# A decoder layer on one core: three vector operations of the second stage given to ScalarE and GpSimd, two moved within VectorE's queue

## The chip, the cores and the metric

One NeuronCore of a Trainium2 chip runs the whole kernel in one launch. The metric is the device time in microseconds, from one execution to the next of the same program; the median of several executions is compared. A profile is one further execution taken by the hardware profiler.

## The reference, cut to what matters

The program computes one decoder layer on 16 sequences of 128 tokens with 256 features, in float32: a first attention with a gate, a cross attention to a context of the same size, and a feed-forward layer of 32 experts with a shared expert, each followed by a layer norm.

```python
x = _layernorm(x + attn(x))                      # first stage
x = _layernorm(x + xattn(x, ctx, ctx))           # second stage
x = _layernorm(x + ffn(x))                       # third stage, with the shared expert in the second

def _layernorm(x, eps=1e-05):
    m, v = mean(x), var(x)
    return (x - m) / sqrt(v + eps)

def xattn(query, key, value):                    # 16 heads of 16 features
    q, k, v = query @ Wq.T, key @ Wk.T, value @ Wv.T
    attn = softmax(q k^T / 4)
    return (attn v) @ Wo.T

def _route(tokens):                              # 4 groups of 8 experts
    scores = sigmoid(tokens @ router.T)
    # the two best groups by their two best scores, in them the four best experts
```

## The kernel before, in words

Every float32 operand of a matrix product is split into two float16 parts, a high one (a rounded copy) and a low one (the rest), and each product is three products of parts. ScalarE makes the high parts, VectorE or GpSimd the low ones by a subtraction.

The program has three stages. The second one, in `cross_attention`, is where the change lies. It runs a loop over steps i on every engine. Each engine has its own written-out list of functions for a step, each with the sequence it works on, as `mins(i - 3, 0)`: step i works on the minima of sequence i - 3 while the output projection is at sequence i - 5, so about eight sequences are in flight. An engine runs its instructions strictly in this order; waits on semaphores tie the engines together. A bank of PSUM is shared by several uses in a fixed turn (`ORDERS`); TensorE waits for the last reader of the bank's use before.

What one step holds, in the order in which data pass (names as in the code, lines of the kernel before):

- TensorE: `scores` (line 1812), `heads_back` (1863), `q_proj` and `k_proj`, `x2_T`, `ao_T` (1871, the transpose of the attention's output ao), `logits` (1894), `counts`, `v_proj`, `mins_T` (1821), `out_proj`, `x1_T` (1778), `scores_T`, and at the end of the stage the shared expert (`sh_in`, `sh_out`).
- VectorE: `mins` (1523, four reductions of the scores), `rsx_` and `ao_` (1577, 1583), `xq_low`, `min_parts` (1530 and 1532, two halves of the minima for the transpose `mins_T`), `xk_low`, `aT_low`, in every second step `places` and `weights`, in the other steps `scores_`, then `x1T_low` (1551), `st` (1591 and 1594, the layer norm's mean and variance), `groups` (from 1615), `c_low` (1563, the context's low part), `x2` (1600, the normalised rows into xs), in every second step `slots_` and `payload` (with wpick, 1685 and 1688) or `picks` and `chosen`, and `we_low` (1570, low parts of two pieces of the experts' weights). Then the next step's `mins`.
- ScalarE: `xq_high`, `xk_high`, `x2T_` (hT, 1468), `aT_high`, `we_high` for the first three pieces of the experts' weights (1412), `minT_`, `x1T_high` (1406), `c_high` (1400), the four exponentials `exps` (1444), `oT_`, `xhl_high` (1463, high part of the normalised rows), `we_high` for the last two pieces (1412).
- GpSimd: two indirect DMAs (1380) that scatter rows to the experts, `we_low` for the first three pieces (1356), `pow_` (1364 and 1366, the variance to the power of -0.5), `xhl_low` (1371), two more indirect DMAs.
- SP issues the loads: the context, the experts' two parts (each when the low parts of the one before are made), and the copies of rows for the scatter.

`x2` has two readers besides the next layer: bank XWO comes free for `q_proj` when it is done (`x2_ready`), and `xhl_high` reads xs. The context's parts are made for sequences 2 to 15 in the second stage, x1T (line 1406) for sequences 3 to 15.

Of the kernel before, what the change touches and what calls it, by code (L numbers as in the profile page):

```python
# [9 lines left out]
ALU = mybir.AluOpType  # L10
ACT = mybir.ActivationFunctionType
# [4 lines left out]
P = 128  # L16
D = 256
KT = D // P
NB = 16
# [32 lines left out]
FRONT, FRONT_X = 2, 3  # L52
# [31 lines left out]
def wait(eng, sem, value):  # L84

    if not isinstance(value, int) or value > 0:
        eng.wait_ge(sem, value)


def live(n, count=NB):  # L90
    return 0 <= n < count
# [1091 lines left out]
def cross_attention(nc, c, ctx_t, experts, consts, rbias_d, out):  # L1183
# [8 lines left out]
    with ExitStack() as st:  # L1192
        def s2(name, shape, dt=F32):
            return st.enter_context(nc.sbuf_tensor(name, shape, dt))
# [7 lines left out]
        xmv = s2("xmv", [P, 2, 2])  # L1202
        xvar = s2("xvar", [P, 2, 1])
        xrstd = s2("xrstd", [P, 2, 1])

        o_bank, shared_banks = banks[4], banks[0:4] + banks[5:8]
        o_heads = o_bank[:].rearrange("p (h d) -> p h d", h=NH)
# [66 lines left out]
        min_hi_r, min_lo_r, xpv_ps = sem("min_hi_r"), sem("min_lo_r"), sem("xpv_ps")  # L1274
        xo_ps, xpv_rec, xpv_rd = sem("xo_ps"), sem("xpv_rec"), sem("xpv_rd")
        aThi_r = sem("aThi_r")
        xln_stat, xln_mv, xln_var, xln_rstd = sem("xln_stat"), sem("xln_mv"), sem("xln_var"), sem("xln_rstd")
        xhl_hi, xhl_lo = sem("xhl_hi"), sem("xhl_lo")
        spread = [sem(f"spread{k}") for k in range(RR)]
        score_step, group_step, pick_step, mask_step, weight_step = (sem(f"{name}_step") for name in ("score", "group", "pick", "mask", "weight"))  # L1280
# [35 lines left out]
        with nc.Block() as block:  # L1316
# [29 lines left out]
            @block.gpsimd  # L1346
            def _(pool):
                for t, v in ((gsum[:, :, NGRP:], PAD), (grep[:], PAD), (cand[:, :, NE:], PAD), (crep[:], PAD)):
                    pool.memset(t, v).then_inc(ones_set, 1)

                def we_low(n):
                    if live(n):
                        k = 0
                        for j, piece in enumerate(PIECES[k]):
                            pool.wait_ge(we_hi_done[k], len(PIECES[k]) * n + j + 1)
                            pool.tensor_tensor(pair(shared.we_lo, piece, n), arrived(piece), pair(shared.we_hi, piece, n), ALU.subtract  # L1356
                                               ).then_inc(we_lo_done[k], 1)

                def pow_(n):
                    if live(n):  # L1360
                        s = n % 2
                        pool.wait_ge(xln_mv, n + 1)
                        wait(pool, x2_ready, n - 1)
                        pool.tensor_scalar(xvar[:, s], xmv[:, s, 1:2], LN_EPS, None, ALU.add).then_inc(xln_var, 1)
                        pool.wait_ge(xln_var, n + 1)
                        pool.tensor_tensor(xrstd[:, s], xvar[:, s], neghalf[:], ALU.pow).then_inc(xln_rstd, 1)

                def xhl_low(n):
                    if live(n):
                        pool.wait_ge(xhl_hi, n + 1)  # L1370
                        pool.tensor_tensor(xhl[:, n % 4, 1], xs[:, n], xhl[:, n % 4, 0], ALU.subtract).then_inc(xhl_lo, 1)

                def scatter(n, k):
                    if live(n):
                        q = n % RR
                        if k == 0:
                            pool.wait_ge(spread[q], 16 * (n // RR + 1))
                            pool.wait_ge(slot_step, SLOT_STEPS * (n // 2 + 1))
                            pool.wait_ge(pay_step, PAY_STEPS * (n // 2 + 1))
                        pool.indirect_dma_start(shared.x_rows, bass.IndirectOffsetOnAxis(ap=slot_ix[:, n, k:k + 1], axis=0),  # L1380
                                                rows4[:, q, k], None).then_inc(shared.scattered[q], 16)

                for i in range(NB + 10):
                    scatter(i - 10, 2)
                    scatter(i - 10, 3)
                    we_low(i - 4)
                    pow_(i - 5)
                    xhl_low(i - 5)
                    scatter(i - 9, 0)
                    scatter(i - 9, 1)  # L1390
                layer.on_gpsimd(pool)

            @block.scalar
            def _(act):
# [51 lines left out]
                def oT_(n):  # L1446
                    if live(n):
                        act.wait_ge(xpv_ps, 4 * (n + 1))
                        wait(act, xo_ps, n)
                        act.activation(oT[:], room["OT"][:], ACT.Copy).then_inc(emptied["OT"], 1)  # L1450

                def aT_high(n):
                    if live(n):
                        act.wait_ge(filled["XT2"], n + 1)
                        wait(act, filled["XWO"], n - 1)
                        act.activation(aT[:, n % 2, 0], features("XT2"), ACT.Copy).then_inc(aThi_r, 1)

                def xhl_high(n):
                    if live(n):
                        act.wait_ge(x2_ready, n + 1)  # L1460
                        wait(act, filled["TX"], n - 3)
                        wait(act, spread[(n - 4) % RR], 16 * ((n - 4) // RR + 1))
                        act.activation(xhl[:, n % 4, 0], xs[:, n], ACT.Copy).then_inc(xhl_hi, 1)
# [25 lines left out]
                for i in range(NB + 11):  # L1489
                    sh_high(i - FIRST_SH - 1)  # L1490
                    xq_high(i - 2)
                    xk_high(i - 2)
                    x2T_(i - 6)
                    aT_high(i - 5)
                    logits_exp(i - 6)
                    we_high(i - 4, 0)
                    xv_(i - 3)
                    minT_(i - 3)
                    x1T_high(i)
                    c_high(i - 1)  # L1500
                    exps(i - 3, 0)
                    exps(i - 3, 1)
                    exps(i - 3, 2)
                    exps(i - 3, 3)
                    oT_(i - 4)
                    xhl_high(i - 5)
                    we_high(i - 6, 1)
                    sh_gate(i - FIRST_SH, 0)
                    sh_gate(i - FIRST_SH, 1)
# [3 lines left out]
            def _(dve):  # L1513
# [5 lines left out]
                def mins(n, g):  # L1519
                    if live(n):  # L1520
                        dve.wait_ge(xsc_ps[g], n + 1)
                        wait(dve, min_lo_r, n - 1)
                        dve.tensor_reduce(mnx[:, n % 2, g], sc_bank[g][:].rearrange("p (h k) -> p h k", h=GH), AX_X, ALU.min).then_inc(xmn_r[g], 1)  # L1523
# [31 lines left out]
                        dve.wait_ge(aThi_r, n + 1)  # L1555
                        dve.tensor_tensor(aT[:, n % 2, 1], features("XT2"), aT[:, n % 2, 0], ALU.subtract).then_inc(emptied["XT2"], 1)

                def c_low(n):
                    if FRONT <= n < NB:
                        dve.wait_ge(chi_r, n + 1)  # L1560
                        wait(dve, filled["XPK"], n - 1)
                        wait(dve, filled["XPV"], n - 1)
                        dve.tensor_tensor(c_lo[:, n % 2], cst[:, n % 2], c_hi[:, n % 2], ALU.subtract).then_inc(clo_r, 1)

                def we_low(n):
                    if live(n):
                        k = 1
# [18 lines left out]
                def st(n):  # L1586
                    if live(n):
# [4 lines left out]
                        dve.wait_ge(xln_stat, n + 1)  # L1592
                        wait(dve, x2_ready, n - 1)
                        dve.bn_aggr(xmv[:, s], xstats[:, s]).then_inc(xln_mv, 1)

                def x2(n):
                    if live(n):
                        s = n % 2
                        dve.wait_ge(xln_rstd, n + 1)
                        dve.tensor_scalar(xs[:, n], room["XWO"][:, 0:D], xmv[:, s, 0:1], xrstd[:, s], ALU.subtract, ALU.mult).then_inc(x2_ready, 1)  # L1600

                def scores_(n):
                    if pair_done(n):
# [106 lines left out]
                for i in range(NB + 11):  # L1710
                    sh_mult(i - FIRST_SH - 1, 0)
                    sh_mult(i - FIRST_SH - 1, 1)
                    mins(i - 3, 0)
                    mins(i - 3, 1)
                    mins(i - 3, 2)
                    mins(i - 3, 3)
                    rsx_(i - 5)
                    ao_(i - 5)
                    xq_low(i - 2)
                    min_parts(i - 3)  # L1720
                    xk_low(i - 2)
                    aT_low(i - 5)
                    places(i - 7)
                    weights(i - 7)
                    if i == NB + 6:
                        dve.tensor_scalar(shared.fill_row[:], shared.count[:], -1.0, None, ALU.add).then_inc(shared.fill_r, 1)
                    sh_low(i - FIRST_SH - 1)
                    scores_(i - 6)
                    x1T_low(i)
                    st(i - 5)  # L1730
                    groups(i - 6)
                    c_low(i - 1)
                    x2(i - 5)
                    slots_(i - 7)
                    payload(i - 7)
                    picks(i - 6)
                    chosen(i - 6)
                    we_low(i - 6)
                    sh_add(i - FIRST_SH - 1)
                    if i == NB + 7:  # L1740
                        layer.count_tiles(dve)
                    if i == NB + 8:
                        layer.add_up_tiles(dve)
                    if i == NB + 9:
                        layer.tables(dve)
# [629 lines left out]
```

## Time and profile before

| | |
|---|---|
| Median of 3 runs | 721.22 us (719.08 to 724.6) |
| Profiled execution | 721.2 us, span 719.4 us |
| TensorE busy, matmul and weight load | 592.2 us (82%), 494.3 us (69%) |
| VectorE (DVE) busy | 522.8 us (73%) |
| ScalarE (ACT) busy | 475.0 us (66%) |
| GpSimd (POOL) busy | 463.1 us (64%) |
| Mean granted TensorE clock | 0.928 of full speed |
| Experts' weights, DMA from issue to landing | 3.4 us (median of 32) |

The span is the time from the first to the last instruction of the profiled execution; what lies around it is 1.8 us. The granted clock has two levels, 1.00 (2.4 GHz) and 0.50 (1.2 GHz); a value between them is a mean over a stretch that had both. In the rows, PE is TensorE's matmul, PEld its weight load, DVE VectorE, ACT ScalarE, POOL GpSimd. What stands in brackets behind an instruction is how long its engine was idle before it and which instruction ended that wait.

### The profile page before, as it was taken

What the parts mean: (1) busy time and instruction counts of PE and PEld (TensorE: products, weight loads), DVE (VectorE), ACT (ScalarE), POOL (GpSimd) and SP (SyncE); (2) the same over time, 40 slices, a digit from 0 to 9 for tenths busy, and PEclk for the clock granted to TensorE, in tenths of its full rate; (3) what the DMA queues carried; (4) which work ended last, traced back from release to release, by engine and by line L of the source; (5) the groups of instructions that cost most, each with busy time, mean ns of one, the idle gap of its engine ahead of it and who ended that gap; (6) DMA issues with size and microseconds to landing.
All of it is one profiled execution on the core that took longest, in us unless ns stands there. A gap on an engine that the chain in (4) does not pass through costs nothing.

```text
span 719.4 us, 24572 instructions
## 1 busy us (share of the span) xinstructions
PE 592.2 (82%) x8258; PEld 494.3 (69%) x8258; DVE 522.8 (73%) x2097; ACT 475.0 (66%) x1309; POOL 463.1 (64%) x592
## 2 busy tenths in 40 slices
PE   1799999999999756787787787887658999999393
PEld 1578898898888545565565665666558998889172
DVE  2988998998888424568878978777747776677274
ACT  3789999998999633665656555675327776776022
POOL 4667899999999871232454654555733777777574
PEclk9999999999999985998988987898899999999787
DMA  9320000001000001222445545352677656673394
GB/s 292 112 55 2 3 3 3 2 17 39 17 3 2 2 2 45 82 72 87 138 119 160 153 129 156 108 176 86 210 223 213 182 150 210 179 203 105 110 327 153
DMA packets 53641, 77.81 MB, mean 108 GB/s; under 512 B 8456, under 2 KB 42512, under 8 KB 52880
## 3 DMA queue, kind: packets, MB, share of 16 engines
q1 hardware_dynamic: 42768, 56.50, 27.1%
q0 software_dynamic: 7632, 16.87, 6.5%
q10 hardware_dynamic: 3120, 2.88, 1.2%
q8 instruction: 69, 1.13, 0.7%
q14 instruction: 52, 0.43, 0.2%
HBM read 48.62 MB, written 27.49 MB: 106 GB/s over the span
## 4 chain that ended last, share of the span: by engine, by line
PE 32%; DVE 11%; issue 7%; ACT 5%; POOL 2%; SPq 2%; DMA 1%; DVEq 0%; ACTq 0%; POOLq 0%
PE bank L1763 6%; PE bank L2279 6%; PE bank L2308 4%; DVE mnx L1523 3%; PE bank L2297 2%; PE bank L1916 2%; PE bank L1812 2%; PE bank L2248 2%; PE bank L1835 2%; ACT pT L1444 2%; PE bank L1878 1%; SPq L1313 1%; PE bank L1863 1%; PE bank L2289 1%; PE bank L1853 1%
## 5 line engine op out<-in xcount | busy, mean ns | idle before, releaser
L2090 POOL DMA_INDIRECT y_rows<-front,ix x95 | 93.9, 988 | 52.0 <-DVE ix L2194 24.9
L566 ACT ACTIVATE sc<-sc,mn 128x128 f32<-128x128 f32 x256 | 82.5, 415 | 3.1 <-DVE mn L785 3.1
L1380 POOL DMA_INDIRECT x_rows<-rows,slot_ix x64 | 64.9, 1013 | 19.4 <-issue 17.7
L2115 ACT ACTIVATE gT<-bank 128x512 f16<-128x512 f16 x95 | 56.4, 595 | 26.5 <-DVE eh_lo L2198 22.3
L1356 POOL TENSOR_TENSOR we_lo<-east,we_hi 128x256 f16<-128x256 f32 x48 | 31.4, 680 | 58.3 <-ACT we_hi L1412 58.3
L785 DVE CUSTOM_DVE_ANT_0 sc<-bank,rel 128x128 f32<-128x128 f32 x256 | 57.5, 286 | 0.8 <-issue 0.5
L1523 DVE TENSOR_REDUCE mnx<-bank 128x4 f32<-128x512 f32 x64 | 39.6, 681 | 10.2 <-PE bank L1812 10.2
L794 DVE TENSOR_TENSOR pT_lo<-bank,pT_hi 128x512 f16<-128x512 f32 x64 | 43.1, 675 | 5.3 <-ACT pT_hi L573 5.1
L1444 ACT ACTIVATE pT<-bank 128x512 f32<-128x512 f32 x64 | 34.7, 594 | 13.6 <-PE bank L1838 11.9
L2190 DVE COPY front<-bank 128x256 f32<-128x256 f32 x63 | 26.8, 425 | 22.9 <-PE bank L2308 21.9
L969 PE MATMUL bank<-hT,w_hi 128*128 128x128 f16 x384 | 41.3, 221 | 1.2 <-POOL hT L376 0.9
L573 ACT ACTIVATE pT_hi<-bank 128x512 f16<-128x512 f32 x64 | 38.5, 603 | 4.4 <-PE bank L928 4.1
L928 PE MATMUL bank<-ident,sc 128*128 128x128 f32 x256 | 39.4, 277 | 1.1 <-DVE k_lo L775 1.1
L2279 PE MATMUL bank<-we_hi,gT 128*128 x252 | 37.8, 273 | 1.5 <-ACT gT L2115 1.2
L2297 PE MATMUL bank<-ident,hT 128*128 128x128 f16 x380 | 36.6, 219 | 2.2 <-DMA hT<-x_rows 1.7
L1812 PE MATMUL bank<-front 32*128 32x256 f16 x384 | 17.8, 330 | 24.3 <-ACT pT L1444 18.9
L1763 PE MATMUL bank<-w_hi,front 128*128 128x256 f16 x120 | 23.9, 296 | 11.6 <-DVE front L1702 11.6
L952 PE MATMUL bank<-w_hi,hT 128*128 128x256 f16 (+1 forms) x128 | 31.8, 331 | 1.1 <-DVE vloc L744 0.8
L2137 ACT ACTIVATE fin<-bank,fshift,frstd 128x256 f32<-128x256 f32 x16 | 9.0, 565 | 34.9 <-DVE fshift L2237 26.6
L1412 ACT ACTIVATE we_hi<-east 128x256 f16<-128x256 f32 (+1 forms) x80 | 31.4, 457 | 0.0
L1812 PEld LDWEIGHTS bank<-front 32*128 32x128 f16 x384 | 11.5, 108 | 28.7 <-issue 28.0
L1835 PE MATMUL bank<-front 32*128 32x128 f16 x768 | 30.5, 229 | 0.6 <-ACT minT L1438 0.6
(317 smaller groups left out, 2354.4 us busy)
## 6 DMA issues: line engine op xcount, KB each, us to landing
east<-in_experts SPq DMA_DIRECT2D x32, 384.0 KB, 3.4
hT<-x_rows SPq DMA_DIRECT2D x95, 129.0 KB, 2.8
rows<-xhl SPq DMA_DIRECT2D x16, 512.0 KB, 4.6
hT<-y_rows SPq DMA_DIRECT2D x16, 512.0 KB, 5.4
x_rows<-pad_block SPq DMA_DIRECT2D x32, 129.0 KB, 2.8
wst<-in_wcat SPq DMA_DIRECT2D x8, 256.0 KB, 7.1
front<-in_ctx_t SPq DMA_DIRECT2D x16, 128.0 KB, 3.7
out<-fin ACTq DMA_DIRECT2D x16, 128.0 KB, 5.0
```

What stands on the lines that cost most here:

```text
L566: done = act.activation(sc[:, g, j], sc[:, g, j], ACT.Exp, bias=mn[:, n % 2, g, j:j + 1], scale=-1.0)
L785: dve.tensor_tensor_reduce(out=sc[:, g, j], in0=sc_bank[g][:, j * P:(j + 1) * P], in1=rel[:, g, j], scale=-1.0, scalar=-NEG, op0=ALU.add, ...
L1380: pool.indirect_dma_start(shared.x_rows, bass.IndirectOffsetOnAxis(ap=slot_ix[:, n, k:k + 1], axis=0), rows4[:, q, k], None).then_inc(shar ...
L1444: act.activation(pT[:, g], scT_bank[g][:].rearrange("p (h q) -> p h q", h=GH), ACT.Exp, scale=-1.0).then_inc(xp_r[g], 1)
L1523: dve.tensor_reduce(mnx[:, n % 2, g], sc_bank[g][:].rearrange("p (h k) -> p h k", h=GH), AX_X, ALU.min).then_inc(xmn_r[g], 1)
L1763: last = pe.matmul(room[u][:, m * width:(m + 1) * width], lhs(x_, k, m), rhs(y_, k, m), start=first and t == 0, stop=t == 5)
L1812: done = pe.matmul(sc_bank[j][:, m * 2 * P:(m + 1) * 2 * P], qq[r, s, m], kk[r, s, m].rearrange("p b t -> p (b t)"), start=t == 0, stop=t ...
L1835: pe.matmul(scT_bank[j][:, at], kk[r, s, m, b], qq[r, s, m], start=t == 0, stop=False)
L2090: pool.indirect_dma_start(c.y_rows, bass.IndirectOffsetOnAxis(ap=ix[:, n % IX], axis=0), yo[:, n % YO], None, bounds_check=NDEST - 1, oob_ ...
L2115: act.activation(gT[:, n % U], GT_BANK[n % len(GT_BANK)], ACT.Copy).then_inc(gt_r, 1)
L2279: done = pe.matmul(GU_BANK[n % len(GU_BANK)][:, 0:2 * EI].rearrange("p (m w) -> p m w", m=2), gT[:, n % U, x_, k], E[y_][k][:, :, bass.ds( ...
L2297: done = pe.transpose(GT_BANK[n % len(GT_BANK)][:, part, k], xg.bitcast(F16)[:, n % G, (part * KT + k) * P:(part * KT + k + 1) * P], c.ide ...
```

## The change

Three pieces of work change their engine and two their place in VectorE's list. `c_low` goes from VectorE to GpSimd, to a place ahead of `we_low` and `pow_`. `x2` goes from VectorE, where it subtracted the mean and multiplied, to ScalarE as one activation (scale 1/sigma, bias -mean/sigma) between `oT_` and `xhl_high`; the bias is a new small operation on GpSimd, xshift, behind the pow. On VectorE `min_parts` goes directly behind `mins`, and `groups` ahead of `st`. TensorE's and SP's lists stay as they are.

```diff
             @block.gpsimd
+                def c_low(n):
+                    if FRONT <= n < NB:
+                        pool.wait_ge(chi_r, n + 1)
+                        wait(pool, filled["XPK"], n - 1)
+                        wait(pool, filled["XPV"], n - 1)
+                        pool.tensor_tensor(c_lo[:, n % 2], cst[:, n % 2], c_hi[:, n % 2], ALU.subtract).then_inc(clo_r, 1)
...
                 def pow_(n):
...
                         pool.tensor_tensor(xrstd[:, s], xvar[:, s], neghalf[:], ALU.pow).then_inc(xln_rstd, 1)
+                        pool.wait_ge(xln_rstd, n + 1)
+                        pool.tensor_scalar(xshift[:, s], xmv[:, s, 0:1], xrstd[:, s], -1.0, ALU.mult, ALU.mult).then_inc(xln_shift, 1)
...
                     scatter(i - 10, 3)
+                    c_low(i - 1)
                     we_low(i - 4)
                     pow_(i - 5)
             @block.scalar
+                def x2(n):
+                    if live(n):
+                        s = n % 2
+                        act.wait_ge(xln_shift, n + 1)
+                        act.activation(xs[:, n], room["XWO"][:, 0:D], ACT.Identity, scale=xrstd[:, s], bias=xshift[:, s]).then_inc(x2_ready, 1)
...
                     oT_(i - 4)
+                    x2(i - 5)
                     xhl_high(i - 5)
                     we_high(i - 6, 1)
             @block.vector
-                def c_low(n):
-                    if FRONT <= n < NB:
-                        dve.wait_ge(chi_r, n + 1)
...
-                        dve.tensor_tensor(c_lo[:, n % 2], cst[:, n % 2], c_hi[:, n % 2], ALU.subtract).then_inc(clo_r, 1)
...
-                def x2(n):
-                    if live(n):
-                        s = n % 2
-                        dve.wait_ge(xln_rstd, n + 1)
-                        dve.tensor_scalar(xs[:, n], room["XWO"][:, 0:D], xmv[:, s, 0:1], xrstd[:, s], ALU.subtract, ALU.mult).then_inc(x2_ready, 1)
...
                     mins(i - 3, 3)
+                    min_parts(i - 3)
                     rsx_(i - 5)
                     ao_(i - 5)
                     xq_low(i - 2)
-                    min_parts(i - 3)
...
                     x1T_low(i)
+                    groups(i - 6)
                     st(i - 5)
-                    groups(i - 6)
-                    c_low(i - 1)
-                    x2(i - 5)
                     slots_(i - 7)
```

GpSimd's queue through one step in the middle of the stage, before: three subtractions for the experts' low parts, the pow, the low part of xhl, and the four scatters that come before the next step's.

```order
L1356 TENSOR_TENSOR we_lo<-east,we_hi 128x256 x3
L1364 TENSOR_SCALAR xvar<-xmv 128x1
L1366 TENSOR_TENSOR xrstd<-xvar,neghalf 128x1
L1371 TENSOR_TENSOR xhl<-xs,xhl 128x256
L1380 DMA x_rows<-rows,slot_ix 69760x258 x4
```

GpSimd's queue through the same step of the changed kernel (its lines are numbered some 10 higher; front is the tile that holds the context and its parts).

```order
L1357 TENSOR_TENSOR front<-front 128x256
L1364 TENSOR_TENSOR we_lo<-east,we_hi 128x256 x3
L1372 TENSOR_SCALAR xvar<-xmv 128x1
L1374 TENSOR_TENSOR xrstd<-xvar,neghalf 128x1
L1376 TENSOR_SCALAR xshift<-xmv,xrstd 128x1
L1381 TENSOR_TENSOR xhl<-xs,xhl 128x256
L1390 DMA x_rows<-rows,slot_ix 69760x258 x4
```

The context's low part now stands first and the bias of the layer norm behind the pow; all that stands behind them in the step comes after them.

ScalarE's queue from the end of a step into the next one, before: context's high part, the exponentials, oT, the high part of xhl, the last two pieces of the experts' weights, and the next step's xq.

```order
L1400 ACTIVATE front<-front 128x256
L1444 ACTIVATE pT<-bank 128x512 x4
L1450 ACTIVATE oT<-bank 128x512
L1463 ACTIVATE xhl<-xs 128x256
L1412 ACTIVATE we_hi<-east 128x256
L1412 ACTIVATE we_hi<-east 128x2x256
L1425 ACTIVATE front<-bank 128x256
```

The same place of the changed kernel.

```order
L1411 ACTIVATE front<-front 128x256
L1455 ACTIVATE pT<-bank 128x512 x4
L1461 ACTIVATE oT<-bank 128x512
L1473 ACTIVATE xs<-bank,xshift,xrstd 128x256
L1480 ACTIVATE xhl<-xs 128x256
L1423 ACTIVATE we_hi<-east 128x256
L1423 ACTIVATE we_hi<-east 128x2x256
L1436 ACTIVATE front<-bank 128x256
```

The normalised rows stand between oT and xhl, ahead of the experts' last two pieces and of the next step's xq.

## Rows read from the trace of the kernel before

**Rows 1.** By stretch: length, busy PE, PEld, DVE, ACT, POOL, granted TensorE clock, DMA.

```profile
387.70:391.00 3.30, 3.17 (x17) 2.16 (x19) 1.68 (x7) 0.75 (x3) 1.37 (x3) 0.50 0.26 51
...
394.50:397.80 3.30, 3.30 (x40) 2.79 (x32) 3.23 (x9) 1.32 (x4) 2.24 (x3) 0.50 0.07 6
...
397.90:403.50 5.60, 5.19 (x69) 3.59 (x69) 4.95 (x14) 3.65 (x11) 4.33 (x6) 1.00 0.58 187
```

**Rows 2.** The chain of waits through one pair of steps: start, us, what.

```profile
376.24 0.39 ACT front L1406
...
378.75 0.42 DVE front L1563
...
379.18 0.46 DVE xs L1600
...
382.57 2.48 DVE mnx L1523 x4
...
403.56 0.39 ACT front L1406
```

**Rows 3.** Timeline of the long turn: start, us, engine, line, operation, [idle before, releaser].

```profile
374.29 1.93 POOL L1356 TENSOR_TENSOR we_lo<-east,we_hi 128x256 f16<-128x256 f32 x3 [0.67 <-ACT we_hi L1412]
...
376.52 0.41 ACT L1400 ACTIVATE front<-front 128x256 f16<-128x256 f32 x1
...
377.79 0.23 POOL L1364 TENSOR_SCALAR xvar<-xmv 128x1 f32<-128x1 f32 x1 [1.57 <-DVE xmv L1594]
...
378.10 0.57 POOL L1366 TENSOR_TENSOR xrstd<-xvar,neghalf 128x1 f32<-128x1 f32 x1
...
379.82 0.43 ACT L1463 ACTIVATE xhl<-xs 128x256 f16<-128x256 f32 x1
...
380.13 0.94 ACT L1412 ACTIVATE we_hi<-east 128x256 f16<-128x256 f32 x2
...
381.64 1.02 DVE L1570 TENSOR_TENSOR we_lo<-east,we_hi 128x256 f16<-128x256 f32 x2
...
385.25 0.42 DVE L1583 TENSOR_TENSOR ao<-bank,rsx 128x256 f32<-128x256 f32 x1
...
385.82 0.41 PE L1871 MATMUL bank<-ident,ao 128*128 128x128 f32 x2 [2.11 <-DVE ao L1583]
...
385.93 0.17 DVE L1530 CAST min_hl<-mnx 128x16 bf16<-128x16 f32 x1
...
386.22 0.87 DVE L1539 SCALAR_TENSOR_TENSOR front<-bank,par,front 128x256 f16<-128x256 f32 x2
```

**Rows 4.** Timeline of the short turn, the same columns.

```profile
390.87 0.39 ACT L1406 ACTIVATE front<-bank 128x256 f16<-128x256 f32 x1 [2.43 <-PE bank L1778]
...
394.35 1.41 PE L1812 MATMUL bank<-front 32*128 32x256 f16 x24 [1.36 <-ACT pT L1444]
...
396.70 2.48 DVE L1523 TENSOR_REDUCE mnx<-bank 128x4 f32<-128x512 f32 x4
...
399.95 0.41 PE L1871 MATMUL bank<-ident,ao 128*128 128x128 f32 x2
...
400.69 0.20 PE L1894 MATMUL bank<-w_hi,hT 128*128 128x32 f16 x2 [0.33 <-ACT hT L1468]
```

**Rows 5.** Timeline of a later step, where DVE did wait for ACT.

```profile
450.59 0.94 ACT L1412 ACTIVATE we_hi<-east 128x256 f16<-128x256 f32 x2
...
451.05 1.30 DVE L1570 TENSOR_TENSOR we_lo<-east,we_hi 128x256 f16<-128x256 f32 x2 [1.76 <-ACT we_hi L1412]
```

**Rows 6.** Single lines of the code: count, ns min/median/max, first and last start.

```profile
L2137 ACT ACTIVATE fin<-bank,fshift,frstd x16: 564/564/567, 687.6 to 711.3; 128x256 f32<-128x256 f32 x16
...
L1406 ACT ACTIVATE front<-bank x13: 384/384/385, 275.5 to 430.9; 128x256 f16<-128x256 f32 x13
```

**Rows 7.** Timeline of the short turn, where a VectorE and a GpSimd operation meet.

```profile
394.91 0.42 DVE L1688 TENSOR_TENSOR wpick<-wpick,wt 128x256 f32<-128x256 f32 x1
...
395.07 0.80 POOL L1371 TENSOR_TENSOR xhl<-xs,xhl 128x256 f16<-128x256 f32 x1 [1.65 <-ACT xhl L1463]
```

More of the change, by code:

```diff
@@ L1204, in cross_attention @@
         xrstd = s2("xrstd", [P, 2, 1])
+        xshift = s2("xshift", [P, 2, 1])
         o_bank, shared_banks = banks[4], banks[0:4] + banks[5:8]
@@ L1276, in cross_attention @@
         aThi_r = sem("aThi_r")
-        xln_stat, xln_mv, xln_var, xln_rstd = sem("xln_stat"), sem("xln_mv"), sem("xln_var"), sem("xln_rstd")
+        xln_stat, xln_mv, xln_var, xln_rstd, xln_shift = sem("xln_stat"), sem("xln_mv"), sem("xln_var"), sem("xln_rstd"), sem("xln_shift")
         xhl_hi, xhl_lo = sem("xhl_hi"), sem("xhl_lo")
@@ L1556, in aT_low @@
                         dve.tensor_tensor(aT[:, n % 2, 1], features("XT2"), aT[:, n % 2, 0], ALU.subtract).then_inc(emptied["XT2"], 1)
-                def c_low(n):
-                    if FRONT <= n < NB:
-                        dve.wait_ge(chi_r, n + 1)
-                        wait(dve, filled["XPK"], n - 1)
-                        wait(dve, filled["XPV"], n - 1)
-                        dve.tensor_tensor(c_lo[:, n % 2], cst[:, n % 2], c_hi[:, n % 2], ALU.subtract).then_inc(clo_r, 1)
                 def we_low(n):
```

## The prediction, made before the changed kernel ran

> **What bounds the kernel now.** I read the page first: no engine is busy over 82% of the span, and its slices from about 290 to 510 us, the second stage, are loosely filled on every engine. So I read the chain of waits for that stage, then the timeline along the chain, then busy time and granted clock by stretch.
>
> In the chain the stage repeats in pairs of steps. I cut each step at the moment ScalarE starts the high half of x1T (code line 1406). A long turn runs from 376.24 to 390.87 us, 14.63 us [rows 2, 4], and a short one from 390.87 to 403.56, 12.69 us [rows 2, 4]; a pair is 27.32 us. The long turn is a VectorE chain: after a layer norm's statistics stand c_low (0.42) and x2 (0.46) [rows 2], then the expert picks, the low halves of the experts' second part (line 1570), and only at 382.57 the four minima [rows 2]. TensorE stands idle for 2.11 us until ao is there at 385.82 [rows 3]. The short turn is led by TensorE and ScalarE: at ao's transpose (399.95) TensorE arrives without idling, and the logits then wait 0.33 us for hT [rows 4].
>
> The clock belongs to this. In the long turn's end the granted clock was 0.50 (387.70 to 391.00), the 1.2 GHz level, behind the 2.11 us of idling; again 0.50 from 394.50, behind 1.36 us of idling ahead of 394.35; from 397.90 to 403.50 it was 1.00, the 2.4 GHz level [rows 1, 3, 4].
>
> **The change, part by part.** Taken alone, the edits to VectorE look like a gain: c_low and x2 leave, 0.42 + 0.46 = 0.88 us per pair on the chain [rows 2], and the picks no longer wait for the normalised rows. groups in front of st only exchanges two pieces of one queue. min_parts behind the minima puts ao 0.29 us later (385.93 to 386.22, the slot that the pair holds now [rows 3]).
>
> But the work that leaves goes into two strict queues, and what is queued behind it matters. On GpSimd, c_low stands ahead of we_low, the pow of the variance and xhl_low. It waits for c_high, which ScalarE starts 0.28 us behind x1T's high half and ends 0.69 us behind it (376.52 + 0.41 - 376.24 [rows 3]). Now we_low is over at 376.22 [rows 3], before c_high even begins, and pow only waits for the statistics. Afterwards we_low waits too. On ScalarE, x2 stands ahead of xhl_high and of the second part of we_high, and line 1570 on VectorE waits for that part, with the next minima behind it. So there is a new chain. I take its durations from rows, counted from the start of line 1406 (0):
>
> - c_high ends at 0.69. A handover between engines is taken at 0.09, a little above the 0.08 between xvar's end and xrstd's start [rows 3]. c_low on GpSimd is not shown; the nearest row is we_low, the same operation in the same shape, 1.93 us for three [rows 3], so 0.64: 0.78 to 1.42. From below, VectorE's 0.42 bounds it, from above the 0.80 of xhl_low where it meets VectorE [rows 7].
> - we_low three times, 1.93: to 3.35. The statistics, moved behind groups, are there by about 2.6 to 3.2, so they are hidden by we_low.
> - xvar and xrstd: 377.79 to 378.67 [rows 3], 0.88: to 4.23. xshift, a new operation on 128x1, is priced by xvar (0.23) with a gap of 0.08: to 4.54. At nothing, or at xrstd's 0.57, it would be 0.3 less or more.
> - x2 on ScalarE: the same form (Identity, scale and bias per row, PSUM to SBUF, 128x256) stands in the last stage at 0.564 us [rows 6]. With the handover it runs from 4.63 to 5.19.
> - xhl_high from about 5.29; the second part of we_high starts 0.31 behind it (379.82 to 380.13 [rows 3]): 5.60.
> - Where VectorE waited for this part already, its low halves ended 1.76 us behind ScalarE's start (450.59 to 451.05 + 1.30 [rows 5]): 7.36. The minima start 0.09 before that end is recorded: 7.27.
>
> Before, the minima started at 382.57 - 376.24 = 6.33 in the long turn and 396.70 - 390.87 = 5.83 in the short one [rows 3, 4]. So the 0.88 is not gained: VectorE now waits for ScalarE in both.
>
> - From the minima to the end of ao it was 385.25 + 0.42 - 382.57 = 3.10 us [rows 2, 3], with min_parts 3.39: 10.66. TensorE's transpose follows 0.15 later: 10.81. Before: 385.82 - 376.24 = 9.58 and 399.95 - 390.87 = 9.08 [rows 3, 4]. That is +1.23 and +1.73.
> - From there to the next x1T the long turn needs 390.87 - 385.82 = 5.05 as now, the short one 403.56 - 399.95 = 3.61 without the 0.33 of waiting for hT, which is then early: 3.28.
>
> New turns: 15.86 and 14.09, a pair 29.95, +2.63 us. TensorE's q_proj also waits for x2 (bank XWO), 0.7 us in the long turn; that is covered, as TensorE would idle 1.8 to 2.6 us ahead of ao anyway. Without that cover it would cost the 0.7. The experts' loads that SP issues behind we_low start up to 5 us later than now; they land in 3.4 us, and ScalarE reads them only behind ao's transpose, about 8 us after the issue, so I count nothing.
>
> One place shows a cost between VectorE and GpSimd: xhl_low, a subtraction of we_low's shape, takes 0.80 us where wpick (line 1688, both inputs in SBUF) starts just ahead of it [rows 7], against we_low's 0.64. In the short turn two wpick operations would now meet we_low on GpSimd, which is on the chain: 2 x 0.16 = 0.3, so a pair costs +2.95. The Trainium skill ("SBUF — State Buffer", section "SBUF: two separate sides") says that a VectorE operation with two SBUF inputs and a GpSimd operation that reads SBUF exclude each other for the whole instruction, whichever starts first. By that rule each meeting could cost up to wpick's whole duration, some 0.8 per pair in place of 0.3, an estimate that would add 2 us to the total.
>
> **The sum.** Line 1406 runs 13 times, the last at 430.9 [rows 6]. The new chain is complete from the step of x1T 6 on: one short turn, four pairs, and the long turn behind the last x1T up to its ao. 1.4 + 0.3 (the first, with its collisions) + 4 x 2.95 + 1.2 = 14.7. At the ends only q_proj waits before that step, and in the last four ScalarE carries 0.56 more ahead of the shared expert and VectorE 0.46 less, and so 4 x 0.46 = 2 less to 4 x 0.56 + 0.7 = 3 more; I take +1, since ScalarE's part comes first there: 15.7.
>
> Then the clock. The short turn's last part took 3.28 without its wait at 1.00; the long turn's, which is at 0.50 from 387.70, took 5.05. Less about 0.2 for the counts that only the long turn waits for, an estimate, that is 1.55 us between the two levels. The idling ahead of ao would now be 2.6 us in the long turn, so I leave it at 0.50, and 1.8 us in the short one, between the 1.36 and the 2.11 that were followed by 0.50. I count half of the five short turns: 2.5 x 1.55 = 3.9. Total +19.6 us. The profiled execution took 721.2 us, the same as the median of 721.22, so 740.8 us.
>
> **The rivals.**
> VectorE stays the bound and its chain is shorter. Then each pair gains 0.88 less what ao loses, 0.3 to 0.9, about 5 us over the stage: 716 us, or some 707 if TensorE's shorter idling also keeps its clock. For it: VectorE is the chain of the long turn now. Against it: the second part of we_high would have to end by about 4.6, when VectorE would reach line 1570 (381.64 - 0.88 - 376.24 = 4.52), and I have it at about 6.5. That is the point from which it decides: x2 would have to start 1.9 us earlier.
> Half clock behind both waits for ao: five short turns at 1.55 and a somewhat earlier fall in the long ones: 745 to 752, say 749 us. For it: both idle times are longer than the 1.36 us that preceded 0.50 in one place.
> The clock comes back to 1.00 in the long turns, since the longer pairs shift against the low stretches: 721.2 + 15.7 - 4.5 x 1.55 = 729.9 us. Against it: more idling per step, not less.
> The new waits come out even with the 0.88: 721 us within 1%. It needs GpSimd to be through its queue 1 us earlier than these rows say.
>
> **How the numbers follow.** The forecast 0.60 (own range 735 to 746), half clock behind both 0.20, clock regained 0.10, even 0.05, VectorE's gain 0.05. Range 729 to 753. A measurement of this kernel can tell about 1% from no change. Slower by over 1% (above 728.4): 0.60 + 0.20 + 0.10 - 0.02 for ends that turn out cheap = 0.88; within 1%: 0.07; faster: 0.05.
>
> **What would show it.** Right: VectorE's line for the experts' second low part waits for ScalarE's we_high in nearly all steps; GpSimd's c_low waits for c_high and its we_low starts behind it; the minima start about 7.3 us behind x1T's high half; TensorE idles about 1.8 us and more ahead of ao's transpose in both turns; a pair takes 30 to 31.5 us. Wrong: pairs at 27.3 us or less, minima that start as soon as the picks are done, or we_low ended before c_high. If the pair is right and the total is not, the ends were mis-sized; if a pair is far from 30 with the waits as described, the clock was.

## The result, and the profile after

The changed kernel takes 747.06 us (median of 10 executions, 743.35 to 750.95), the kernel before on the same chip 721.74 (10 executions). The ratio is 1.0359, 95% interval 1.0327 to 1.0391: slower, by about 25 us. The profiled execution of the changed kernel took 746.27 us (span 744.5, mean granted clock 0.921); forecast were 740.8, range 729 to 753. The median is 1 us above the range that the forecast gave for itself (735 to 746) and inside the one of the rival with half clock behind both waits (745 to 752).

A turn is again cut where ScalarE starts x1T's high half (line 1417 now). In every second step VectorE picks the experts; such a step is called a picking step here, and its turn is the long turn of the kernel before. The first view is the timeline of a picking step, the one that answers to [rows 3]: start, us, engine, line, operation, in brackets the idle time before it and what ended it.

```profile
388.58 0.38 ACT L1417 ACTIVATE front<-bank 128x256 f16<-128x256 f32 x1 [0.85 <-PE bank L1781]
...
389.35 0.67 POOL L1357 TENSOR_TENSOR front<-front 128x256 f16<-128x256 f32 x1 [3.59 <-ACT front L1411]
...
389.98 1.93 POOL L1364 TENSOR_TENSOR we_lo<-east,we_hi 128x256 f16<-128x256 f32 x3
390.08 0.60 DVE L1622 TENSOR_TENSOR gsum<-g 128x8 f32<-128x8 f32 x1
...
391.99 0.23 POOL L1372 TENSOR_SCALAR xvar<-xmv 128x1 f32<-128x1 f32 x1
...
392.98 0.28 POOL L1376 TENSOR_SCALAR xshift<-xmv,xrstd 128x1 f32<-128x1 f32 x1
...
393.30 0.56 ACT L1473 ACTIVATE xs<-bank,xshift,xrstd 128x256 f32<-128x256 f32 x1 [1.00 <-POOL xshift L1376]
...
394.21 0.92 ACT L1423 ACTIVATE we_hi<-east 128x256 f16<-128x256 f32 x2
...
394.64 1.31 DVE L1581 TENSOR_TENSOR we_lo<-east,we_hi 128x256 f16<-128x256 f32 x2 [0.74 <-ACT we_hi L1423]
...
395.88 2.47 DVE L1541 TENSOR_REDUCE mnx<-bank 128x4 f32<-128x512 f32 x4
...
398.58 0.24 DVE L1548 CAST min_hl<-mnx 128x16 bf16<-128x16 f32 x1 [0.23 <-DVE mnx L1541]
...
399.24 0.42 DVE L1594 TENSOR_TENSOR ao<-bank,rsx 128x256 f32<-128x256 f32 x1
...
399.81 0.41 PE L1874 MATMUL bank<-ident,ao 128*128 128x128 f32 x2 [1.75 <-DVE ao L1594]
```

Follow it from line to line: context's low part on GpSimd waits for ScalarE (its 3.59 us of idling ends there), the experts' low parts stand behind it, the power of -0.5 of the variance (xrstd, "the root" from here on) and the bias behind those, ScalarE's normalised rows wait 1.00 us for the bias, the experts' last high parts stand behind the rows, and VectorE waits 0.74 us for them before it may go on to the minima. Those start 395.88 - 388.58 = 7.30 us into the turn, where it was 6.33 before [rows 2]; ao's transpose follows at 11.23, before at 9.58 [rows 3].

The second view lists who waited for whom from 270 to 540 us: us in total, times, longest.

```profile
POOL front L1357 <- ACT front L1411: 92.0, 14, 11.2
...
PE bank L1874 <- DVE ao L1594: 31.1, 15, 3.0
...
DVE we_lo L1581 <- ACT we_hi L1423: 23.1, 14, 4.6
...
ACT xs L1473 <- POOL xshift L1376: 18.4, 13, 3.6
```

VectorE's wait for the experts' high parts, 23.1 us in 14 steps, is the bottom of the chain. In the same list of the kernel before it was 3.1 us in 2 steps:

```profile
PE bank L1871 <- DVE ao L1583: 16.5, 10, 3.3
...
DVE we_lo L1570 <- ACT we_hi L1412: 3.1, 2, 1.8
```

The third view is of single stretches of the changed kernel: length, busy PE, PEld, DVE, ACT, POOL, granted clock, DMA share and GB/s.

```profile
385.60:388.40 2.80, 2.80 (x33) 2.19 (x32) 2.04 (x7) 1.83 (x7) 0.17 (x1) 1.00 0.18 67
...
400.20:404.60 4.40, 4.40 (x37) 3.02 (x33) 2.37 (x11) 1.94 (x7) 0.00 (x0) 0.61 0.10 34
...
416.60:420.40 3.80, 3.80 (x32) 2.56 (x29) 1.81 (x6) 1.83 (x7) 0.00 (x0) 0.68 0.11 40
```

The first and the third are the same work, the part of a short turn behind ao's transpose, with the clock once at its upper level throughout and once partly at the lower one.

The fourth view gives the first and the last start of two lines: x1T, and the third stage's first gate product.

```profile
L1417 ACT ACTIVATE front<-bank x13: 384/384/385, 277.6 to 452.7; 128x256 f16<-128x256 f32 x13
...
L2118 ACT ACTIVATE gT<-bank x95: 587/597/599, 567.7 to 689.6; 128x512 f16<-128x512 f16 x95
```

So the profile's own +25.1 us can be laid out. The first x1T starts 2.1 us later (275.5 before [rows 6]). From there to the last x1T it is 175.1 us where it was 155.4 [rows 6]: +19.7, of which 18.7 fall in the nine turns from sequence 6 on and 1.0 in the three ahead of them. From the last x1T to the first gT it is 115.0 against 109.5 (gT began at 540.4 before): +5.5. What is left, -2.2, lies in the third stage. The first and the last of these are not the change's: among the kernels below, which are the same there, the first x1T starts anywhere from 275.0 to 278.0 us, and the time from the first gT on is 176.2 to 179.5.

### The profile page after: what moved, and what is told of

Its sections match the earlier page's. It is cut to its first block and busy times, and to the rows that moved or that the text cites. A ratio compares the mean times of both kernels' runs of the same rounds, so it can differ in the third digit from the quotient of the medians.

```text
span 744.5 us, 24581 instructions
## 1 busy us (share of the span) xinstructions
PE 599.9 (81%) x8258; PEld 499.4 (67%) x8258; DVE 520.7 (70%) x2067; ACT 483.3 (65%) x1325; POOL 475.8 (64%) x622
## 5 line engine op out<-in xcount | busy, mean ns | idle before, releaser
L1357 POOL TENSOR_TENSOR front<-front 128x256 f16<-128x256 f32 x14 | 9.4, 675 | 92.0 <-ACT front L1411 92.0
L573 ACT ACTIVATE pT_hi<-bank 128x512 f16<-128x512 f32 x64 | 38.6, 604 | 4.4 <-PE bank L928 4.1
L1581 DVE TENSOR_TENSOR we_lo<-east,we_hi 128x256 f16<-128x256 f32 (+1 forms) x32 | 20.7, 685 | 23.2 <-ACT we_hi L1423 23.1
L1766 PE MATMUL bank<-w_hi,front 128*128 128x256 f16 x120 | 26.8, 325 | 11.8 <-DVE front L1707 11.8
L1815 PE MATMUL bank<-front 32*128 32x256 f16 x384 | 16.9, 317 | 24.1 <-ACT pT L1455 18.9
L1874 PE MATMUL bank<-ident,ao 128*128 128x128 f32 x32 | 7.1, 305 | 31.1 <-DVE ao L1594 31.1
```

The lines of the kernel that those rows point to most:

```text
L573: act.activation(pT_hi[:, g % 2], pT_bank[g][:].rearrange("p (h k) -> p h k", h=GH), ACT.Copy).then_inc(pThi_r[g], 1)
```

## The experiments

Eleven kernels, in 4 to 12 executions each. Six are the changed kernel with one part undone or moved, three the kernel before with one part of the change, and two have four edits. For short, "rows" is x2, the normalised rows, and "weights" is the second part of we_high on ScalarE. Context's low part and the rows are the two that changed engine; the bias on GpSimd is new and goes with the rows. Starts within a turn are counted as above, and are read from one profiled execution of each kernel. The kernel before had medians of 720.75, 721.2 and 719.74 us in the three sets.

**Context's low part last on GpSimd.**

```diff
-                    c_low(i - 1)
                     we_low(i - 4)
                     pow_(i - 5)
                     xhl_low(i - 5)
+                    c_low(i - 1)
```

> The changed kernel with c_low behind xhl_low in GpSimd's list, all else as changed. Chain theory (c_low at the head of GpSimd's queue delays we_low, the pow, x2 on ScalarE, the experts' second part and so VectorE's minima): x2 then starts about 4.0 us behind x1T's high half in the long turn in place of 4.7, and about 3.7 in the short one; the minima start at about 6.6 and 6.4 in place of 7.3 to 7.6. A pair gets about 1.9 us shorter and the total falls to 736 to 741 us, not to 721, since x2 still stands ahead of the experts' second part on ScalarE. Rival (the place in the queue does not matter, the work itself is what GpSimd and ScalarE carry too much of): 745 to 748 us.

741.61 us (737.27 to 743.35), ratio 1.0297 [1.0230, 1.0364], a little over the range given. The interval overlaps the changed kernel's, but none of its four executions is above the lowest of the changed kernel's ten (743.35). The rows do start earlier, at 4.0 us in the picking steps and 3.6 in the others for 4.7 and 5.0, but the minima only at 7.05 and 6.65. The timeline of this kernel shows what took the rest:

```profile
389.52 0.67 POOL L1381 TENSOR_TENSOR xhl<-xs,xhl 128x256 f16<-128x256 f32 x1 [1.13 <-ACT xhl L1480]
...
389.78 1.78 DVE L1581 TENSOR_TENSOR we_lo<-east,we_hi 128x256 f16<-128x256 f32 x2 [0.67 <-ACT we_hi L1423]
...
390.15 0.86 POOL L1357 TENSOR_TENSOR front<-front 128x256 f16<-128x256 f32 x1
```

VectorE's two subtractions take 1.78 us where they took 1.31 above, for they now run beside two subtractions of GpSimd.

**The weights ahead of the rows on ScalarE.**

```diff
+                    we_high(i - 6, 1)
                     x2(i - 5)
                     xhl_high(i - 5)
-                    we_high(i - 6, 1)
```

> The changed kernel with ScalarE's high parts of the experts' second part ahead of x2 and xhl_high, all else as changed; c_low still heads GpSimd's queue. Chain theory: VectorE no longer waits for this part, the minima start about 6.1 us (long turn) and 5.6 us (short turn) behind x1T's high half, pairs are some 3 us shorter, total 725 to 732 us, although x2 itself starts no earlier (4.7). Rival (x2's lateness costs through q_proj, which waits for bank XWO, and not through VectorE): 742 to 748 us. Rival (queue on GpSimd is the limit by itself): no change, 745 to 748 us.

723.29 us (721.35 to 730.93, 11 executions), ratio 1.0032 [1.0005, 1.0060]. Its profiled execution is the slowest one, at 730.93. The rows start no earlier than before this edit (4.7 to 5.5), and still nearly all of the loss is gone: the minima start at 6.2 in the picking steps and 5.2 to 5.4 in the others. In the timeline VectorE no longer waits for the weights in eight of the nine turns, as they come ahead of the rows now:

```profile
405.75 0.95 ACT L1423 ACTIVATE we_hi<-east 128x256 f16<-128x256 f32 x2
...
406.21 1.21 DVE L1581 TENSOR_TENSOR we_lo<-east,we_hi 128x256 f16<-128x256 f32 x2
...
406.90 0.56 ACT L1473 ACTIVATE xs<-bank,xshift,xrstd 128x256 f32<-128x256 f32 x1 [0.20 <-POOL xshift L1376]
```

The ends answer to it too: from the last x1T to the first gT it is 110.1 us, while in the changed kernel and in the five of its variants that leave the weights at their place it is 114.5 to 117.0.

**The minima's halves at their old place, behind xq_low.**

```diff
-                    min_parts(i - 3)
                     rsx_(i - 5)
                     ao_(i - 5)
                     xq_low(i - 2)
+                    min_parts(i - 3)
```

> The changed kernel with min_parts back behind xq_low. Chain theory with ao on it: ao ends 0.6 us earlier in each turn (0.23 of waiting for the last minimum, 0.24 and 0.17 of work), some 9 turns in the middle and 4 at the end: 739 to 742 us. Rival (the order within VectorE after the minima is covered by TensorE): 745 to 748 us.

734.83 us (734.49 to 734.98), ratio 1.0213 [1.0158, 1.0267]: 12 us back where about 6 were expected. The minima start as before the edit (7.3 and 7.6), ao's transpose 0.7 us earlier behind them. In nine turns that is 6.3 us. Another 4.7 us are gained behind ao's transpose in the profiled execution (33.8 us for 38.5), where the granted clock is 1.00 throughout in seven of the nine turns against three: two of the four long turns, at 14.2 us, now need 3.7 us there, where the changed kernel's needed 4.5 to 5.7.

**Context's low part back on VectorE, behind st.**

```diff
             @block.gpsimd
...
-                    c_low(i - 1)
...
             @block.vector
...
                     st(i - 5)
+                    c_low(i - 1)
```

> The changed kernel with c_low back on VectorE, behind st and ahead of the picks; x2 stays on ScalarE. Chain theory: GpSimd's we_low and pow no longer wait for c_high, x2 starts at about 4.0 and 3.7 us as with c_low last on GpSimd, and VectorE's 0.42 more is hidden where it waits for ScalarE: 735 to 742 us. Rival (taking work off VectorE was the useful part, and giving 0.42 back costs): 747 to 751 us.

734.22 us (730.92 to 737.08), ratio 1.0205 [1.0138, 1.0271], just under the range given. The rows start as in the first experiment or a little later (3.6 us, in picking steps 4.15), the minima 0.3 to 0.5 us before it (6.17 and 6.73): with no subtraction of the context on GpSimd VectorE's two took 1.30 again. So even with its work back, VectorE reaches the minima earlier.

**The rows back on VectorE, context's low part first on GpSimd as changed.**

```diff
             @block.scalar
...
-                    x2(i - 5)
...
             @block.vector
...
                     st(i - 5)
+                    x2(i - 5)
```

> The changed kernel with x2 back on VectorE (behind st, without the bias operation); c_low still heads GpSimd's queue. Chain theory: the late pow hits VectorE directly, x2 starts about 4.35 us behind x1T's high half on VectorE and the picks or the payload behind it, the minima start at about 7.7 us in both turns: 744 to 752 us, no better than the change as a whole. Rival (the move of x2 to ScalarE is what costs): 720 to 727 us.

756.26 us (754.98 to 759.88), ratio 1.0485 [1.0444, 1.0525], beyond even the range of the theory that expected a loss. The root on GpSimd is late by context's low part and the three subtractions, VectorE waits for it 1.1 us in picking steps and 2.7 in the others, and all its other work stands behind: minima at 8.1 and 7.8, turns of 16.9 and 17.2 us. With context's low part there, the move of the rows to ScalarE was a help.

**st ahead of groups, as before.**

```diff
-                    groups(i - 6)
                     st(i - 5)
+                    groups(i - 6)
```

> The changed kernel with st ahead of groups again. Chain theory: the statistics come earlier, but the pow stands behind we_low on GpSimd, so x2 starts at 4.7 as before this edit; 744 to 748 us. Rival (statistics late behind groups): 738 to 742 us.

744.67 us (744.14 to 745.6), ratio 1.0327 [1.0288, 1.0367], which overlaps the changed kernel's interval: this edit is worth nothing that these runs can tell.

**The kernel before, with context's low part alone on GpSimd, last in its list.**

```diff
             @block.gpsimd
...
                     xhl_low(i - 5)
+                    c_low(i - 1)
...
             @block.vector
...
-                    c_low(i - 1)
```

> The kernel before with one edit, c_low on GpSimd behind xhl_low (x2 on VectorE, all orders as before). If VectorE's chain in the long turn is what bounds the kernel before, the minima start 0.42 us earlier there (5.9 in place of 6.33): 717 to 720 us. If the work on GpSimd costs by itself: above 723 us.

723.75 us (721.42 to 729.29, 12 executions), ratio 1.0039 [1.0013, 1.0065]: a miss. An operation of 0.42 us left VectorE and the minima came no earlier, at 6.34 in the picking steps (6.33 before) and 6.2 in the others (5.83). First a picking step, then one of the others, from its timeline:

```profile
381.43 0.67 POOL L1379 TENSOR_TENSOR xhl<-xs,xhl 128x256 f16<-128x256 f32 x1 [1.66 <-ACT xhl L1472]
...
381.61 0.53 DVE L1645 COPY crep<-ctop 128x8 f32<-128x8 f32 x1
...
397.44 1.60 DVE L1572 TENSOR_TENSOR we_lo<-east,we_hi 128x256 f16<-128x256 f32 x2
...
397.64 0.85 POOL L1357 TENSOR_TENSOR front<-front 128x256 f16<-128x256 f32 x1
```

In the picking step a copy of 128x8 takes 0.53 us and ends with GpSimd's subtraction (382.14 and 382.10). In the other step VectorE's two subtractions take 1.60 us (1.50 in most) for 1.02 [rows 3], beside the very operation that was given away. So it looks as if GpSimd hands back what VectorE saved; the next experiment tries it.

**The same with context's low part in GpSimd's idle time** ahead of xhl_low, where the 1.66 us of idling are:

```diff
                     pow_(i - 5)
+                    c_low(i - 1)
                     xhl_low(i - 5)
-                    c_low(i - 1)
```

> The kernel before with context's low part alone moved to GpSimd, but between the reciprocal root and the low half of the normalised rows, where GpSimd idles 1.66 us, in place of behind that low half. If what took the gain there was VectorE held beside GpSimd (the copy at 0.53 for 0.21 us in picking steps, the weights' low halves at 1.60 for 1.02 in the others): both back at their old lengths, minima at 6.0 us in picking steps and 5.8 in the others, 716 to 721 us. Rival: the gain is missing because the normalised rows then wait for the reciprocal root anyway; the minima stay at 6.2 to 6.3 us, 722 to 725 us.

719.37 us (711.73 to 723.04), ratio 0.9974 [0.9928, 1.0020]: no difference, for the kernel before had 719.74 in this set. The non-picking half came as expected: VectorE's two subtractions are back at 1.02 and the minima at 5.7. The picking half did not:

```profile
380.35 0.67 POOL L1379 TENSOR_TENSOR xhl<-xs,xhl 128x256 f16<-128x256 f32 x1 [1.02 <-ACT xhl L1472]
...
380.53 0.52 DVE L1645 COPY crep<-ctop 128x8 f32<-128x8 f32 x1
...
382.59 0.68 DVE L1532 TENSOR_REDUCE mnx<-bank 128x4 f32<-128x512 f32 x1
```

The same place of the kernel before:

```profile
380.33 0.67 POOL L1371 TENSOR_TENSOR xhl<-xs,xhl 128x256 f16<-128x256 f32 x1 [1.66 <-ACT xhl L1463]
...
380.82 0.21 DVE L1643 COPY crep<-ctop 128x8 f32<-128x8 f32 x1
```

Those turns start within 0.02 us of each other (376.26 and 376.24). VectorE reached the copy 0.29 us earlier without context's low part, and left it at 381.05 against 381.03, when GpSimd's xhl_low was over (381.02 and 381.00). So in the picking steps the end of xhl_low was a second limit just behind VectorE's own list, and it is not moved by taking work off VectorE.

**Four edits together**, those of the first, second, third and sixth experiment: context's low part last on GpSimd, the weights ahead of the rows on ScalarE, halves and groups at their old places.

> c_low on GpSimd behind xhl_low, x2 on ScalarE behind the experts' second part, min_parts and st at their old places: the two moves without a queue in their way. Chain theory: VectorE waits for nobody, the minima start at about 5.5 in the long turn and 5.3 in the short one, ao's transpose 0.9 us earlier in the long turn, total 713 to 719 us unless the clock falls more often (then 720 to 725). Rival (x2 on ScalarE delays q_proj through bank XWO, at 5.3 in place of 4.5): 722 to 728 us.

709.03 us (706.0 to 711.49), ratio 0.9841 [0.9810, 0.9871]: faster than both kernels, and than expected. Minima at 5.2 and 5.5, turns of 12.2 to 12.65 us of either kind, mean clock 0.949.

**The rows alone on ScalarE, late:** the kernel before with this single part of the change (the root's bias on GpSimd with it). The weights pass ahead of the high half of the normalised rows by it.

```diff
             @block.scalar
...
                     oT_(i - 4)
-                    xhl_high(i - 5)
                     we_high(i - 6, 1)
+                    x2(i - 5)
+                    xhl_high(i - 5)
...
             @block.vector
...
                     c_low(i - 1)
-                    x2(i - 5)
```

> The kernel before with one part of the change alone, and that late: the normalised rows on ScalarE, behind the weights' high halves that VectorE waits for; context's low part stays on VectorE behind st, halves and groups at their old places. If each step taken off VectorE gives its 0.34 to 0.46 us: the minima begin 0.35 us later than where both are gone (5.5 and 5.9 us behind the start of x1T's high half, against 5.17 and 5.52), half of the gain stays, 712 to 717 us. Rival: context's low part on GpSimd brings nothing even there, as GpSimd gives back what VectorE saves; then this kernel is as fast as the one with both, 706 to 711 us.

708.88 us (707.87 to 710.66), ratio 0.9852 [0.9819, 0.9884]. The rival was right: this one part of the change gives as much as the four edits together. A picking step, 372.61 being its start:

```profile
375.13 0.42 DVE L1573 TENSOR_TENSOR front<-front 128x256 f16<-128x256 f32 x1
...
376.19 0.94 ACT L1415 ACTIVATE we_hi<-east 128x256 f16<-128x256 f32 x2
...
376.74 0.17 DVE L1647 COPY crep<-ctop 128x8 f32<-128x8 f32 x1
377.02 0.57 ACT L1465 ACTIVATE xs<-bank,xshift,xrstd 128x256 f32<-128x256 f32 x1
...
377.52 1.02 DVE L1580 TENSOR_TENSOR we_lo<-east,we_hi 128x256 f16<-128x256 f32 x2
...
378.12 0.95 POOL L1374 TENSOR_TENSOR xhl<-xs,xhl 128x256 f16<-128x256 f32 x1 [2.44 <-ACT xhl L1472]
378.46 2.48 DVE L1533 TENSOR_REDUCE mnx<-bank 128x4 f32<-128x512 f32 x4
...
381.70 0.41 PE L1874 MATMUL bank<-ident,ao 128*128 128x128 f32 x2 [0.30 <-DVE ao L1593]
```

The weights end at 377.13, before VectorE needs them at 377.52, and xhl_low has moved behind the copy, which is down to 0.17 us. The minima start at 5.85 (5.2 in the other steps), and TensorE idles 0.30 us here ahead of ao's transpose (1.4 in some picking steps), not 2.11 [rows 3]. Turns are 12.78 and mostly 11.74 us where they were 14.63 and 12.69 [rows 2, 4]. Of the 10.5 us that the nine turns lose, 4.4 lie ahead of ao's transpose and 6.2 behind it, where the granted clock was 1.00 in all nine turns; in the kernel before it was 0.68 to 0.71 on average there in the four long ones. No run has the weights ahead of xhl's high half with the rows still on VectorE, so what that order alone would bring is not shown; in the kernel before, the weights ended at 4.83 us in the long turn and VectorE came to them at 5.40 without a wait [rows 2, 3].

**The four edits, with context's low part in GpSimd's idle time:** as the kernel with the four, but c_low between the root and xhl_low.

> Both steps off VectorE and late, halves and groups at their old places, as in the fastest so far, and context's low part on GpSimd in its idle stretch ahead of the low half of the normalised rows. TensorE's wait of 0.72 us for context's low part should go and the weights' low halves on VectorE (1.02 to 1.21) stay at 1.02: 703 to 710 us. Rival: context's low part pushes the low half of the normalised rows or meets VectorE's picks, nothing gained, 709 to 714 us.

710.09 us (708.31 to 711.03), ratio 0.9862 [0.9829, 0.9895]: as fast as with c_low last, and as with the rows alone. Nothing is gained, as the rival had it: where context's low part is made no longer matters.

## Why the prediction came out as it did

**The mechanism held.** The chain is the one that was written down: the minima at 7.27 in the long turn (measured 7.30 in the turn shown) and, with the collisions, 7.57 in the short one (7.54 to 7.60 in four of five). TensorE idles 1.75 to 2.95 us ahead of ao's transpose, and pairs take 30.8 to 31.7 us, 30 to 31.5 being the sign that was given. The handover of 0.09 us was read between two instructions of one engine; between ScalarE's c_high, which ended 0.69 us into the turn shown, and GpSimd's c_low it measured 0.08. That the wait for the weights decides it is shown by the second experiment: it leaves context's low part first on GpSimd and the rows late, only takes the weights out from behind them, and 747.06 becomes 723.29. The part of GpSimd's queue in front of the root is shown by the first (5 us back, though the intervals overlap) and the fourth (13 us back). The parts don't add up, since they stand one behind the other.

**The minima's halves were mis-sized.** The forecast took 0.29 us for them ahead of ao. From the minima's start to ao's transpose it is 3.9 us with them and 3.24 with them undone, 0.7 each. The row shows why: the first half now waits 0.23 us for the last reduction, directly behind it, and takes 0.24 for 0.17; before, other work lay between [rows 3]. Over nine turns this is 9 x 0.4 = 3.6 us more than forecast.

**The clock was mis-sized the other way.** Behind ao's transpose the three short turns with the clock up need 3.12 us (forecast 3.28), the other two 4.32 and 4.74 (forecast 4.83 for half of five). But the nine turns together need 38.5 us there, against 38.6 before, so the forecast's net cost of 2.3 us (3.9 of clock less 5 x 0.33) did not come. The errors of the halves and of the clock go opposite ways, so it is in part luck that the nine turns cost 18.7 us where 17.4 were forecast. The reason given for the clock, the length of idling ahead of ao, does not hold by itself: 2.80 us of it at 385.46 were followed by 1.00, 2.79 us at 416.24 by 0.68. What decides is left open. Nor was it the rival with half clock behind both waits, whose range holds the measured time: three of the five short turns kept 1.00, and what lifts the total above the forecast is the halves and the ends.

**The ends were mis-sized.** Forecast were +2.2 us behind the last x1T (1.2 for the turn there and 1 for the ends), measured are +5.5. The error was to price ScalarE's extra 0.56 us against VectorE's missing 0.46 there, as if only the lengths counted, where the order of ScalarE's list goes on making VectorE wait: with the weights first it is 110.1 us, +0.6.

**The collisions were right for the chain, and looked for on the wrong engine.** In a short turn GpSimd's three subtractions took 2.18 us beside wpick, 0.25 more than in the turn shown, forecast 0.3. VectorE paid more, off the chain here: the second wpick took 0.78 us for 0.42 [rows 7], and in the turn shown gsum took 0.60 us where it took 0.17 before.

```profile
375.32 2.18 POOL L1364 TENSOR_TENSOR we_lo<-east,we_hi 128x256 f16<-128x256 f32 x3
...
377.01 0.78 DVE L1693 TENSOR_TENSOR wpick<-wpick,wt 128x256 f32<-128x256 f32 x1
```

The rule that was weighed stands in the Trainium skill ("SBUF — State Buffer", section "SBUF: two separate sides") for VectorE operations in a 2-port performance mode and, against GpSimd operations that read SBUF, for those with two SBUF inputs: whichever engine starts first has the shared ports for its whole instruction, and the other is blocked. gsum's 0.60 us agrees for two inputs. The copies of 0.53 and 0.52 us, which have one input and end 0.03 to 0.04 us behind GpSimd's subtraction, would fall under the 2-port mode, though no run shows the mode. The 0.8 us per pair on the chain that was estimated by the rule, as the most it could cost, did not come. One meeting disagrees: in the kernel before gsum ran its usual 0.17 us inside GpSimd's xrstd (378.10 to 378.67 [rows 3]), which reads 128x1 from SBUF:

```profile
378.27 0.17 DVE L1617 TENSOR_TENSOR gsum<-g 128x8 f32<-128x8 f32 x1
```

**The first rival was real, though more than one edit away.** VectorE would have stayed the bound if the weights ended by about 4.6 us; 716 us was put to that case, and 707 with the clock kept. In the second experiment they end at 4.53 in most turns, and the kernel takes 723.29: there the halves, groups and context's low part are still as in the changed kernel. With the rows alone moved, behind the weights, these end at 377.13 - 372.61 = 4.52, and the kernel takes 708.88. What the forecast did not see is that the rows' move alone brings this, and context's low part nothing.

## What to carry to other kernels

Before work is given to an engine with time to spare, write down what stands behind its new place in that engine's queue and who waits for that; here the rows on ScalarE gained 11 us alone and behind the weights, while the changed kernel, with the rows ahead of the weights, lost 25, of which taking the weights out from behind them gave 24 back. An operation taken off the bound engine gains only down to the next limit, so look for what ends just behind it, and try the moves one at a time: of the change's parts one held all the gain, at another place in its queue. When work moves between VectorE and GpSimd, look at what the other engine runs at that time: here the subtraction that was given away came back as longer instructions of VectorE.

## What the runs showed of the hardware that was not expected

A VectorE copy of 128x8, 0.17 us alone, took 0.52 and 0.53 beside a GpSimd subtraction of 128x256, and ended with it; so did a sum of 128x8 at 0.60 for 0.17, while a GpSimd operation on 128x1 did not hold that sum at all. Two VectorE subtractions of 128x256 took 1.60 and 1.78 us for 1.02 and 1.30 when they met one more of GpSimd's. Such a delay stands in no list of waits of these profiles: only the instruction's own duration shows it.
